# First projections two groups in flight with the folding behind them, and a last norm shared by three engines

## The chip, the cores and the metric

The kernel runs on one core of a Trainium2 chip. The metric is the device time of one execution in microseconds (us). A core has five engines that run side by side, each in the order of its own program: TensorE (PE, its weight loads PEld), VectorE (DVE), ScalarE (ACT), GpSimd (POOL) and SyncE (SP, which here issues nearly all DMAs). They wait for each other by semaphores.

## What is computed

The input `x` is 4 x 1024 x 128, float32. Four blocks follow each other, each with a residual: an attention whose queries and keys are divided by their norms, a six-node graph of attentions ("ffn"), a state-space scan, and the ffn again. Cut to what bears on the change:

```python
def _layernorm(x, axis=-1, eps=1e-05): return (x - mean) / sqrt(var + eps)
qkv = einsum('bnc,fc->bnf', x, qkv_w);  q, k, v = split(qkv, 3)
q = q / max(norm(q), 1e-12);  k = k / max(norm(k), 1e-12)      # over all 128 columns
attn = softmax((q / sqrt(8)) @ (k / sqrt(8)) / temperature);  out = (attn @ v) @ proj_w + proj_b
q = ew[c, 0] * (nodes[in_q] @ We[eq] + be[eq]); ...  o = _mha(q, k, v, Wq[c], Wk[c], Wv[c], Wo[c])
nodes[c] = act_w[c] * o + q
ffn(x) = _layernorm(nodes[5], eps=1e-6) * ln_g + ln_b
x = x + attn_a(_layernorm(x)); x = x + ffn(_layernorm(x)); x = x + scan(_layernorm(x)); x = x + ffn(_layernorm(x))
```

## The kernel before

`x` stays in SBUF for the whole run as `xres`, 32 tiles of 128 rows by 128 columns. Work outside the attentions goes in NG = 8 groups of four tiles (512 rows). Each stage is a `Phase`: its own tiles and semaphores, and a barrier of all engines at its end, so stages follow one another strictly. All orders are written out by hand; there is no scheduler. PSUM has eight banks of 512 columns.

The stages that the change touches are at both ends of the program:

- **Folding** (`fold_weights`): six nodes' raw weights (512 KB each) are loaded, each node takes six matmuls, of two passes each in the profile (L129 to L134), DVE scales the products into `wf`, six more matmuls (L137) and one addition (L160) give the last bias, and `wf` is stored to DRAM (L121), to be loaded by the ffn stages much later.
- **First projections** (`project_first`): `x` is loaded in one DMA (L238). Per group DVE takes mean and variance (L183 to L190), ACT the root (L196), DVE writes `xn` (L204) and adds the projection's bias to `xres` (L276). PE turns `xn` (L353), ACT copies the result to `xT` (L311), PE projects with 12 matmuls (24 passes, L361) into banks 1 to 3. ACT squares and sums (L316) and takes the norms (L320), DVE inverts them and writes `qkn`, and copies v out into `vt` (L290, L293). PE turns the heads (L374) and ACT copies them to `heads` (L332). SP stores both for the attention. PE may project group j + 1 only when DVE has emptied the banks of group j (`wait(pe, qkn_ready, j)`).
- **The last norm** (`between` with `out_dram`, tag "leave"): the last node is loaded as `nt` (L1256), PE turns it to rows (L1295) into one of two banks, DVE takes mean and variance (L1186 to L1193), ACT the root (L1198), DVE the inverse (L1202), then `scaled` = (node - mean) * gamma (L1360), then `xres` += `scaled` / deviation (L1368). POOL adds beta to `xres` beforehand (L1481). SP stores each group (L1270). The bank of group j is free when `scaled` of group j is written.

In the same function ScalarE normalises x for the other stages, from SBUF (`xn<-xres`, L1414).

Of the kernel before, what the change touches and what calls it, by code (L numbers as in the profile page):

```python
# [23 lines left out]
ALU = mybir.AluOpType  # L24
# [3 lines left out]
P = 128  # L28
# [3 lines left out]
NG = NT // 4  # L32
# [68 lines left out]
def fold_weights(nc, banks, wraw, scal, bias, wf_dram):  # L101

    with ExitStack() as ctx:
        ph = Phase(nc, ctx, "fold")
        raw = ph.sb("raw", [P, NODES, 8 * P])
        sc = ph.sb("sc", [P, NODES, 4])
        be = ph.sb("be", [P, NODES, 3])
        wf = ph.sb("wf", [P, NODES, WF_N])
        bv = ph.sb("bv", [P, NODES])
        bq = ph.sb("bq", [P, NODES])  # L110
        loaded, folded, vbias, cbias, cbias_out, stored = (ph.sem(n) for n in (
            "loaded", "folded", "vbias", "cbias", "cbias_out", "stored"))
        with nc.Block() as block:
            @block.sync
            def _(sp):
                for c in range(NODES):
                    sp.dma_start(raw[:, c, :], wraw[c]).then_inc(loaded, 16)
                sp.dma_start(sc[:, :, :], scal).then_inc(loaded, 16)
                sp.dma_start(be[:, :, :], bias).then_inc(loaded, 16)
                sp.wait_ge(cbias_out, 1)  # L120
                sp.dma_start(wf_dram.rearrange("c p n -> p c n"), wf[:, :, :]).then_inc(stored, 16)  # L121
                sp.wait_ge(stored, 16)

            @block.tensor
            def _(pe):
                pe.wait_ge(loaded, 16 * (NODES + 2))
                for c in range(NODES):
                    wek, wev, wq, wk, wv, weq = (raw[:, c, m * P:(m + 1) * P] for m in (1, 2, 3, 4, 5, 7))
                    nc.tensor.matmul(banks[:, c, 0:P], wek, wk, start=True, stop=True)  # L129
                    nc.tensor.matmul(banks[:, c, P:2 * P], wev, wv, start=True, stop=True)  # L130
                    nc.tensor.matmul(banks[:, c, 2 * P:3 * P], weq, wq, start=True, stop=True)
                    nc.tensor.matmul(banks[:, c, 386:387], wq, be[:, c, 0:1], start=True, stop=True)
                    nc.tensor.matmul(banks[:, c, 384:385], wk, be[:, c, 1:2], start=True, stop=True)
                    nc.tensor.matmul(banks[:, c, 385:386], wv, be[:, c, 2:3], start=True, stop=True).then_inc(folded, 1)  # L134
                pe.wait_ge(vbias, NODES)
                for c in range(NODES):
                    nc.tensor.matmul(banks[:, 6, c:c + 1], wf[:, c, WF_O:WF_O + P], bv[:, c:c + 1],  # L137
                                     start=True, stop=True).then_inc(cbias, 1)

            @block.vector  # L140
            def _(dve):
                dve.wait_ge(loaded, 16 * (NODES + 2))
                nc.vector.memset(wf[:, :, WF_BH + 1:WF_O], 0.0)
                nc.vector.memset(wf[:, :, WF_CB + 1:WF_N], 0.0)
                for c in range(NODES):
                    nc.vector.tensor_scalar(wf[:, c, WF_Q:WF_Q + P], raw[:, c, 0:P], sc[:, c, 0:1], None, ALU.mult)
                    nc.vector.tensor_scalar(wf[:, c, WF_O:WF_O + P], raw[:, c, 6 * P:7 * P], sc[:, c, 3:4], None, ALU.mult)
                    nc.vector.tensor_scalar(bq[:, c:c + 1], be[:, c, 0:1], sc[:, c, 0:1], None, ALU.mult)
                    dve.wait_ge(folded, c + 1)
                    nc.vector.tensor_scalar(wf[:, c, WF_QH:WF_QH + P], banks[:, c, 2 * P:3 * P], sc[:, c, 0:1], DH ** -0.5,  # L150
                                            ALU.mult, ALU.mult)
                    nc.vector.tensor_scalar(wf[:, c, WF_BH:WF_BH + 1], banks[:, c, 386:387], sc[:, c, 0:1], DH ** -0.5,
                                            ALU.mult, ALU.mult)
                    nc.vector.tensor_scalar(wf[:, c, WF_K:WF_K + P], banks[:, c, 0:P], sc[:, c, 1:2], None, ALU.mult)
                    nc.vector.tensor_scalar(wf[:, c, WF_V:WF_V + P], banks[:, c, P:2 * P], sc[:, c, 2:3], None, ALU.mult)
                    nc.vector.tensor_scalar(wf[:, c, WF_BK:WF_BK + 1], banks[:, c, 384:385], sc[:, c, 1:2], None, ALU.mult)
                    nc.vector.tensor_scalar(bv[:, c:c + 1], banks[:, c, 385:386], sc[:, c, 2:3], None,
                                            ALU.mult).then_inc(vbias, 1)
                dve.wait_ge(cbias, NODES)
                nc.vector.tensor_tensor(wf[:, :, WF_CB], banks[:, 6, 0:NODES], bq[:, :], ALU.add).then_inc(cbias_out, 1)  # L160

class Norm:


    def __init__(self, ph, name, eps):
        self.eps = eps
        self.stats = ph.sb(f"{name}_stats", [P, 4, 6])
        self.mean_var = ph.sb(f"{name}_mean_var", [P, 4, 2])  # L170
        self.var_eps = ph.sb(f"{name}_var_eps", [P, 4])
        self.dev = ph.sb(f"{name}_dev", [P, 4])
        self.rdev = ph.sb(f"{name}_rdev", [P, 4])
        self.stats_done = ph.sem(f"{name}_stats_done")
        self.aggr_done = ph.sem(f"{name}_aggr_done")
        self.var_ready = ph.sem(f"{name}_var_ready")
        self.dev_ready = ph.sem(f"{name}_dev_ready")
        self.rdev_ready = ph.sem(f"{name}_rdev_ready")

    def variance(self, nc, dve, tiles, j, past):  # L180

        for t in range(4):
            last = nc.vector.bn_stats(self.stats[:, t, :], tiles(t))  # L183
        last.then_inc(self.stats_done, 1)
        wait_apart(dve, past, (self.stats_done, j + 1))
        for t in range(4):
            last = nc.vector.bn_aggr(self.mean_var[:, t, :], self.stats[:, t, :])
        last.then_inc(self.aggr_done, 1)
        dve.wait_ge(self.aggr_done, j + 1)
        nc.vector.tensor_scalar(self.var_eps[:, :], self.mean_var[:, :, 1], self.eps, None,  # L190
                                ALU.add).then_inc(self.var_ready, 1)

    def root(self, nc, act, j):

        act.wait_ge(self.var_ready, j + 1)
        nc.scalar.activation(self.dev[:, :], self.var_eps[:, :], ACT.Sqrt).then_inc(self.dev_ready, 1)  # L196

    def apply(self, nc, dve, out, tiles, j):

        dve.wait_ge(self.dev_ready, j + 1)  # L200
        nc.vector.reciprocal(self.rdev[:, :], self.dev[:, :]).then_inc(self.rdev_ready, 1)
# [1642 lines left out]
```

## Time and profile before

| | us |
|---|---|
| median of three runs (lowest, highest) | 6106.34 (6105.9, 6107.55) |
| the profiled execution: its own time | 6105.6 |
| its span, first to last instruction | 6103.6 |
| PE busy / DVE / ACT / POOL | 5638.2 / 5129.5 / 4329.1 / 1444.1 |
| mean granted TensorE clock | 0.963 of 2.4 GHz |

The timeline is in us from the start of the span. A row of it gives start, time from the first to the end of the last instruction of the row, engine, line, operation, what is written and read, how many, and in brackets how long the engine had been idle and what ended that. Short instructions of one engine overlap by some 0.1 us, so a row's time is not its count times one's duration. A row of windows gives start and end, length, then busy time and count of PE, PEld, DVE, ACT and POOL, the granted clock, DMA share and GB/s. Lines are those of the kernel before.

### The profile page before, as it was taken

Reading aid. Unit: us, or ns where it says so; the run is one execution under the profiler, and the core shown is the slowest. Engines: PE = TensorE matmul, PEld = TensorE weight load, DVE = VectorE, ACT = ScalarE, POOL = GpSimd, SP = SyncE. Lnnn points to the kernel's source line nnn. Section 1 sums busy time; section 2 is a strip of 40 time slices with the busy share of each in tenths; the row PEclk is TensorE's granted clock in tenths of the full one; section 3 lists DMA queues with packets and bytes.
Section 4 is the critical chain, followed back from the end, with each engine's and each line's share of the span. In section 5 each row is a group of like instructions: output and inputs, shape, how many; then the busy total and the mean of one; then the engine's idle time right before and its main releaser. Section 6 shows DMA issues by size and latency. Waiting matters only on the chain. (4 is left out here: it accounts for less than half of the span.)

```text
span 6103.6 us, 105513 instructions
## 1 busy us (share of the span) xinstructions
PE 5638.2 (92%) x40004; PEld 1742.0 (29%) x40004; DVE 5129.5 (84%) x8768; ACT 4329.1 (71%) x5084; POOL 1444.1 (24%) x1659
## 2 busy tenths in 40 slices
PE   5799987999999999999996775999999999999996
PEld 4122222222222222222222332222222222222221
DVE  4899966888888888888875996888888888888885
ACT  2477774777777777777774554677777777777774
POOL 0122201212212212212204985212212212212211
PEclk8799997999999999999997997899999999999998
DMA  3222203222222122122112333222222122122121
GB/s 125 80 77 77 66 23 98 66 83 93 64 84 93 63 86 93 61 88 93 62 45 67 123 121 104 69 84 93 63 86 93 62 87 93 62 87 90 63 77 51
DMA packets 275289, 487.07 MB, mean 80 GB/s; under 512 B 82004, under 2 KB 103636, under 8 KB 273764
## 3 DMA queue, kind: packets, MB, share of 16 engines
q1 hardware_dynamic: 272868, 477.24, 24.6%
q8 instruction: 315, 5.16, 0.4%
q10 hardware_dynamic: 1920, 3.15, 0.2%
q14 instruction: 186, 1.52, 0.1%
HBM read 219.29 MB, written 48.91 MB: 44 GB/s over the span
## 5 line engine op out<-in xcount | busy, mean ns | idle before, releaser
L896 DVE TENSOR_REDUCE ffn_half_max<-banks 128x1 f32<-128x512 f32 x6144 | 3795.6, 679 | 545.4 <-PE banks L605 517.4
L735 ACT ACTIVATE ffn_probs<-banks 128x1024 f32<-128x1024 f32 x3072 | 2977.1, 1021 | 696.7 <-PE banks L622 675.1
L622 PE MATMUL banks<-ffn_q_stack,ffn_k_stack 64*128 64x512 bf16 (+1 forms) x12288 | 2434.8, 379 | 31.1 <-ACT ffn_probs L735 4.1
L605 PE MATMUL banks<-ffn_k_stack,ffn_q_stack 64*128 64x512 bf16 x6144 | 2154.8, 386 | 32.7 <-DMA ffn_q_stack<-ffn_q_parts 26.7
L634 PE MATMUL banks<-ffn_probs,ffn_v 128*32 128x512 f32 x12288 | 1635.6, 605 | 0.0
L622 PEld LDWEIGHTS banks<-ffn_q_stack,ffn_k_stack 64*128 64x128 bf16 (+1 forms) x12288 | 728.1, 94 | 1537.6 <-ACT ffn_probs L735 1044.3
L605 PEld LDWEIGHTS banks<-ffn_k_stack,ffn_q_stack 64*128 64x128 bf16 x6144 | 571.0, 94 | 900.7 <-DVE ffn_half_max L896 686.8
L867 POOL CAST ffn_max_parts<-ffn_negmax 128x16 bf16<-128x16 f32 x192 | 37.9, 198 | 2827.2 <-DVE ffn_negmax L901 2827.2
L896 DVE TENSOR_REDUCE first_half_max<-banks 128x1 f32<-128x512 f32 x1024 | 631.9, 679 | 43.9 <-PE banks L605 41.7
L735 ACT ACTIVATE first_probs<-banks 128x1024 f32<-128x1024 f32 x512 | 497.7, 1021 | 130.3 <-PE banks L622 127.9
L622 PE MATMUL banks<-first_q_stack,first_k_stack 64*128 64x512 bf16 (+1 forms) x2048 | 402.8, 380 | 10.0 <-ACT first_probs L735 3.6
L605 PE MATMUL banks<-first_k_stack,first_q_stack 64*128 64x512 bf16 x1024 | 365.4, 394 | 37.5 <-DMA first_q_stack<-first_q_parts 32.1
L634 PEld LDWEIGHTS banks<-ffn_probs,ffn_v 128*32 128x32 f32 x12288 | 242.0, 108 | 368.6 <-issue 366.9
L965 POOL TENSOR_TENSOR ffn_oT<-ffn_oT,ffn_rspread 128x512 f32<-128x512 f32 x96 | 122.2, 1273 | 745.1 <-DMA ffn_rspread<-reciprocals 655.5
L1713 DVE TENSOR_TENSOR_SCAN scan_hs<-banks,scan_bu 128x1024 f32<-128x1024 f32 x128 | 289.9, 2284 | 3.2
L634 PE MATMUL banks<-first_probs,first_v 128*32 128x512 f32 x2048 | 272.3, 604 | 0.0
L1616 PE MATMUL banks<-scan_hc,ident 128*128 128x512 f32 x512 | 258.4, 619 | 4.5 <-DVE xres L1693 4.2
L1663 ACT ACTIVATE banks<-scan_in_delta,scan_nega 128x1024 f32<-128x1024 f32 x128 | 143.1, 1118 | 166.4 <-DVE scan_hs L1713 162.9
L622 PEld LDWEIGHTS banks<-first_q_stack,first_k_stack 64*128 64x128 bf16 (+1 forms) x2048 | 121.8, 94 | 260.5 <-ACT first_probs L735 196.1
L768 ACT ACTIVATE ffn_max_rows<-banks 12x512 bf16<-12x512 f32 x192 | 112.7, 587 | 78.8 <-PE banks L583 78.8
L1741 POOL TENSOR_TENSOR scan_hc<-scan_hs,scan_c_sb 128x1024 f32<-128x1024 f32 x64 | 150.6, 2353 | 40.0 <-DVE scan_hs L1713 37.4
L1741 POOL TENSOR_TENSOR scan_hc<-scan_hs,scan_c_dma 128x1024 f32<-128x1024 f32 x64 | 150.6, 2352 | 7.1 <-DVE scan_hs L1713 7.1
(224 smaller groups left out, 3733.2 us busy)
## 6 DMA issues: line engine op xcount, KB each, us to landing
ffn_k_stack<-ffn_k_parts SPq DMA_DIRECT2D x576, 128.0 KB, 2.6
ffn_q_stack<-ffn_q_parts SPq DMA_DIRECT2D x560, 128.0 KB, 2.4
scan_c_dma<-scan_bc SPq DMA_DIRECT2D x64, 512.0 KB, 3.8
ffn_xk<-node_values SPq DMA_DIRECT2D x48, 512.0 KB, 4.6
ffn_xq<-node_values SPq DMA_DIRECT2D x48, 512.0 KB, 5.6
ffn_xv<-node_values SPq DMA_DIRECT2D x48, 512.0 KB, 7.2
ffn_oT<-ffn_ctx_sb SPq DMA_DIRECT2D x768, 32.0 KB, 2.0
ffn_xr<-node_values SPq DMA_DIRECT2D x48, 512.0 KB, 4.3
```

The source lines that it names most:

```text
L605: nc.tensor.matmul(a_bank(key), qs[pa][rows, 4 * b + pair, qb * P:(qb + 1) * P], ks[pa][rows, 4 * b + pair, half * HALF:(half + 1) * HALF] ...
L622: return nc.tensor.matmul(out[:, b, :], ks[p][rows, at, kb * P:(kb + 1) * P], qs[p][rows, at, (g % 2) * HALF:(g % 2 + 1) * HALF], start=ma ...
L634: mm = nc.tensor.matmul(banks[32 * j:32 * j + 32, PV_BANK, :], vs[p][:, kb, (g // 2) * 4 + j, :], probs[:, (4 * step + j) % RING, :], star ...
L735: nc.scalar.activation(probs[:, at:at + 2, :], b_banks(key), ACT.Exp).then_inc(s.b_taken, 1)
L768: nc.scalar.activation(max_rows[:, :], b_banks(key)[0:12, 0, :], ACT.Copy).then_inc(s.b_taken, 1)
L867: ns.tensor_copy(parts[0], src).then_inc(step, 1)
L896: nc.vector.tensor_reduce(half_max[:, g % 2, r % 2, (r % 8) // 2, b, r // 8:r // 8 + 1], a_bank(key), AX.X, ALU.max, negate=True).then_inc ...
L965: nc.gpsimd.tensor_tensor(oT[:, cols], oT[:, cols], rspread[:, cols], ALU.mult).then_inc(s.normed, 1)
L1616: mm = nc.tensor.matmul(banks[:, y_bank + half, :], ident[:, :], hc[g % 4][:, half * HALF:(half + 1) * HALF], start=(n == 0), stop=(n == N ...
L1663: nc.scalar.activation(decay[g % 2], scan["delta"][:, b * S:(b + 1) * S], ACT.Exp, scale=nega[:, n:n + 1]).then_inc(decay_ready, 1)
L1713: nc.vector.tensor_tensor_scan(hs[g % 3][:, :], decay[g % 2], bu[g % 3][:, :], 0.0, ALU.mult, ALU.add).then_inc(h_ready, 1)
L1741: nc.gpsimd.tensor_tensor(hc[g % 4][:, :], hs[g % 3][:, :], c_rows[:, :], ALU.mult).then_inc(hc_ready, 1)
```

## The change

`fold_weights` goes; its work moves into `project_first`. Loads come in the order x of group 0, projection weights, x of group 1, two small ones, x of groups 2 to 7, then the folding's. Most tiles of the projections are doubled, and q and k have two pairs of banks; v and the turned x have one bank each. ACT instead of DVE empties v's bank, in two instructions per group (`take_v`), and only then may PE project the next group. The heads are turned 128 wide (8 instead of 16 transposes) and copied in two instructions instead of four. POOL instead of DVE adds the projection's bias, fills constants, and scales two of the folding's weights. The folding's matmuls come after the last projection. The loops over groups are written out.

In the last norm ACT writes `scaled` = node / deviation - mean / deviation from PSUM (with two per-row operands), DVE multiplies a whole group by gamma in one instruction into `product`, and POOL adds it to `xres`. A bank is free when ACT has normalised it.

```diff
-def fold_weights(nc, banks, wraw, scal, bias, wf_dram):
...
+def project_first(nc, banks, xres, ident, x_dram, wqkv, temp_rows, proj_b, qk_dram, v_dram, wraw, scal, bias, wf_dram):
...
+        qk_bank, v_bank, x_bank, turn_bank = ((1, 2), (7, 0)), 3, 4, (5, 6)
+        fold_bank, sum_bank = (4, 3, 1, 2, 7, 0), 4
...
+                load_x(0)
+                sp.dma_start(wt[:, :], wqkv).then_inc(w_loaded, 16)
+                load_x(1)
...
+                    sp.dma_start(raw[:, c, :], wraw[c]).then_inc(raw_loaded, 16)
...
                 def project(j):
                     pe.wait_ge(xT_copied, j + 1)
-                    wait(pe, qkn_ready, j)
...
+                    wait(pe, qkn_ready, j - 1)
+                    wait(pe, v_out, j)
...
+                pe.wait_ge(w_loaded, 16)
+                for j in range(NG):
+                    turn_x(j)
+                    if j > 1:
+                        turn_heads(j - 2)
+                    project(j)
+                turn_heads(NG - 2)
+                pe.wait_ge(raw_loaded, 16 * (NODES + 2))
+                pe.wait_ge(xT_copied, NG)
+                fold(0)
+                pe.wait_ge(v_out, NG)
+                fold(1)
+                fold(2)
+                fold(3)
+                turn_heads(NG - 1)
+                fold(4)
+                fold(5)
+                pe.wait_ge(vbias, NODES)
+                pe.wait_ge(prepared, NODES)
+                for c in range(NODES):
+                    nc.tensor.matmul(banks[:, sum_bank, 400 + c:401 + c], wf[:, c, WF_O:WF_O + P], bv[:, c:c + 1],
+                                     start=True, stop=True).then_inc(cbias, 1)
...
+                for j in range(NG):
+                    normalise(j)
+                    if j + 1 < NG:
+                        variance(j + 1)
+                    if j > 0:
+                        scale_heads(j - 1)
+                scale_heads(NG - 1)
+                dve.wait_ge(raw_loaded, 16 * (NODES + 2))
+                for c in range(NODES):
+                    fold(c)
...
+                def take_v(j):
+                    at = j % 2
+                    wait(act, v_stored[at], 32 * (j // 2))
+                    for hg in range(2):
+                        op = nc.scalar.activation(
+                            vt[at][:, hg, :, :, 0:D1],
+                            banks[:, v_bank, :].rearrange("p (t c) -> p t c", c=C)[:, :, 64 * hg:64 * hg + 64].rearrange(
+                                "p t (h d) -> p t h d", d=D1), ACT.Copy)
+                    op.then_inc(v_out, 1)
...
+                ln.root(nc, act, 0)
+                act.wait_ge(temp, 1)
+                act.wait_ge(const, 4)
+                for j in range(NG):
+                    copy_turned(j)
+                    if j + 1 < NG:
+                        ln.root(nc, act, j + 1)
+                    if j > 0:
+                        norms(j - 1)
+                        take_v(j - 1)
+                    if j > 1:
+                        take_heads(j - 2)
+                norms(NG - 1)
+                take_v(NG - 1)
+                take_heads(NG - 2)
+                take_heads(NG - 1)
...
+                pool.wait_ge(loaded, 32)
+                for j in range(NG):
+                    pool.wait_ge(x_normed, j + 1)
+                    nc.gpsimd.tensor_tensor(x_rows(j), x_rows(j), pb[:, None, :].to_broadcast([P, 4, C]), ALU.add
+                                            ).then_inc(biased, 1)
...
-                    wait(pe, scaled_ready, j - 1)
+                    wait(pe, normed if out_dram is not None else scaled_ready, j - 1)
...
+                def scale_normed(j):
+
+                    at = j % 2
+                    dve.wait_ge(normed, j + 1)
+                    if j == 0:
+                        dve.wait_ge(const, 16)
+                    wait(dve, x_ready, j - 1)
+                    nc.vector.tensor_tensor(product[at][:, :, :], scaled[at][:, :, :],
+                                            gb[:, 0:1, :].to_broadcast([P, 4, C]), ALU.mult).then_inc(scaled_ready, 1)
...
-                        add(j)
+                        if more:
+                            node_ln.inverse(nc, dve, j + 1)
+                            node_ln.shifts(nc, dve, j + 1)
+                        scale_normed(j)
...
+                def normalise_node(j):
+                    act.wait_ge(node_ln.shift_ready, j + 1)
+                    wait(act, scaled_ready, j - 1)
+                    for t in range(4):
+                        op = nc.scalar.activation(scaled[j % 2][:, t, :], banks[:, node_bank[j % 2], t * P:(t + 1) * P],
+                                                  ACT.Identity, scale=node_ln.rdev[j % 2][:, t:t + 1],
+                                                  bias=node_ln.shift[j % 2][:, t:t + 1])
+                    op.then_inc(normed, 1)
...
+                        else:
+                            pool.wait_ge(scaled_ready, j + 1)
+                            pool.wait_ge(biased, j + 1)
+                            nc.gpsimd.tensor_tensor(x_rows(j), x_rows(j), product[j % 2][:, :, :], ALU.add
+                                                    ).then_inc(x_ready, 1)
```

The program's order shows what stands between what. First PE in the projections, before: the loop's body, where `xn` are the turned rows, `wt,xT` the projection and `qkn` the heads.

```order
L353 MATMUL banks<-ident,proj_xn 128x128 x4
L361 MATMUL banks<-proj_wt,proj_xT 128x128 x12
L374 MATMUL banks<-ident,proj_qkn 64x128 x16
L381 REGISTER_ALU
L381 COMPARE_AND_BRANCH
```

The same place on PE in the changed kernel, and the way into the folding:

```order
L178 MATMUL banks<-ident,proj_xn 128x128 x4
L197 MATMUL banks<-ident,proj_qkn 128x128 x8
L188 MATMUL banks<-proj_wt,proj_xT 128x128 x12
L197 MATMUL banks<-ident,proj_qkn 128x128 x8
L204 MATMUL banks<-proj_raw 128x128
L205 MATMUL banks<-proj_raw 128x128
```

The heads' transposes moved from behind the projection to the place ahead of it, and belong to the group two back; the folding has moved from ahead of all projections to behind them.

ScalarE in the same stage of the changed kernel, one group: copy of the turned x, root, squares, norm, v, heads.

```order
L301 ACTIVATE proj_xT<-banks 128x512
L1178 ACTIVATE proj_ln_dev<-proj_ln_var_eps 128x4
L307 ACTIVATE proj_square,proj_sumsq<-banks 128x128 x8
L311 ACTIVATE proj_norm<-proj_sumsq 128x8
L317 ACTIVATE proj_vt<-banks 128x32x8 x2
L327 ACTIVATE proj_heads<-banks,proj_tscale 128x512
L328 ACTIVATE proj_heads<-banks 128x512
```

The two instructions of L317 are new on this engine and stand behind eight squares and a norm of the same group.

In the last norm, VectorE before, one group (numbers are the two buffers):

```order
L1186 BN_STATS leave_node_ln_stats0<-banks 128x6 x4
L1190 BN_AGGR leave_node_ln_mean_var0<-leave_node_ln_stats0 128x2 x4
L1193 TENSOR_SCALAR leave_node_ln_var_eps0<-leave_node_ln_mean_var0 128x4
L1202 RECIPROCAL leave_node_ln_rdev1<-leave_node_ln_dev1 128x4
L1360 SCALAR_TENSOR_TENSOR leave_scaled1<-banks,leave_node_ln_mean_var1,leave_gb 128x128 x4
L1368 SCALAR_TENSOR_TENSOR xres<-leave_scaled1,leave_node_ln_rdev1,xres 128x128 x4
```

ScalarE in the last norm of the changed kernel, where before it had the roots alone:

```order
L1178 ACTIVATE leave_node_ln_dev0<-leave_node_ln_var_eps0 128x4
L1178 ACTIVATE leave_node_ln_dev1<-leave_node_ln_var_eps1 128x4
L1413 ACTIVATE leave_scaled0<-banks,leave_node_ln_shift0,leave_node_ln_rdev0 128x128 x4
L1178 ACTIVATE leave_node_ln_dev0<-leave_node_ln_var_eps0 128x4
L1413 ACTIVATE leave_scaled1<-banks,leave_node_ln_shift1,leave_node_ln_rdev1 128x128 x4
```

Each group's normalising stands behind the root of the next group. GpSimd in the last norm of the changed kernel, where before it had eight additions of beta in a row:

```order
L1491 TENSOR_TENSOR xres<-xres,leave_gb 128x512 x3
L1525 TENSOR_TENSOR xres<-xres,leave_product0 128x512
L1491 TENSOR_TENSOR xres<-xres,leave_gb 128x512
L1525 TENSOR_TENSOR xres<-xres,leave_product1 128x512
L1491 TENSOR_TENSOR xres<-xres,leave_gb 128x512
```

From the fourth on, each addition of beta has moved behind an addition of a product.

## Rows read from the trace of the kernel before

**Rows 1.** Busy time by stage, the projections (PEclk: granted clock)
```profile
41.61:160.12 118.51, 58.50 (x352) 55.27 (x352) 57.19 (x268) 43.24 (x185) 0.00 (x0) 0.83 0.41 126
```

**Rows 2.** Timeline of the folding: start, duration, engine, line, what, count
```profile
2.97 3.08 SPq L117 DMA_DIRECT2D fold_raw<-wraw_dram  x6
...
13.92 0.80 PE L129 MATMUL banks<-fold_raw 128*128 128x128 f32 x2 [13.92 <-DMA fold_be<-bias_dram]
...
28.88 0.57 PE L134 MATMUL banks<-fold_be,fold_raw 128*128 128x1 f32 x2
...
33.54 0.17 DVE L160 TENSOR_TENSOR fold_wf<-banks,fold_bq 128x6 f32<-128x6 f32 x1 [2.81 <-PE banks L137]
...
41.61 0.89 SPq L238 DMA_DIRECT2D xres<-x_dram  x1
```

**Rows 3.** Timeline of the first projection group
```profile
52.94 0.85 DVE L183 BATCH_NORM_STATS2 proj_ln_stats<-xres 128x6 f32<-128x128 f32 x4
...
59.35 4.50 PE L361 MATMUL banks<-proj_wt,proj_xT 128*128 128x128 f32 x24 [0.69 <-ACT proj_xT L311]
63.69 0.60 PE L353 MATMUL banks<-ident,proj_xn 128*128 128x128 f32 x4
...
63.89 0.28 ACT L316 ACTIVATE proj_square<-banks 128x128 f32<-128x128 f32 x1 [4.03 <-PE banks L361]
...
66.09 0.21 ACT L320 ACTIVATE proj_norm<-proj_sumsq 128x8 f32<-128x8 f32 x1
66.21 0.58 ACT L311 ACTIVATE proj_xT<-banks 128x512 f32<-128x512 f32 x1
```

**Rows 4.** Groups by line, 0 to 200 us: busy us, mean ns
```profile
L361 PE MATMUL banks<-proj_wt,proj_xT 128*128 128x128 f32 x192 | 37.9, 385 | 31.2 <-DVE proj_vt L293 30.5 <-ACT proj_xT L311 0.7
...
L290 DVE TENSOR_SCALAR proj_qkn<-banks,proj_rnorm 128x128 f32<-128x128 f32 x64 | 19.2, 340 | 1.3 <-DVE proj_rnorm L284 1.2
...
L276 DVE TENSOR_TENSOR xres<-xres,proj_pb 128x512 f32 (+1 forms) x8 | 5.5, 692 | 0.3
```

**Rows 5.** Timeline of the last projection group
```profile
141.97 1.91 PE L374 MATMUL banks<-ident,proj_qkn 128*64 128x128 f32 x16
...
142.17 0.28 ACT L316 ACTIVATE proj_square<-banks 128x128 f32<-128x128 f32 x1 [5.91 <-PE banks L361]
```

**Rows 6.** Timeline of the last norm's start: the node loads and first transposes
```profile
6059.16 0.33 SPq L1256 DMA_DIRECT2D leave_nt<-node_values  x1
...
6063.25 2.10 PE L1295 MATMUL banks<-ident,leave_nt 128*128 128x128 f32 x8 [8.47 <-DMA leave_nt<-node_values]
```

**Rows 7.** Timeline of ScalarE in the stage into the scan
```profile
3239.68 1.65 ACT L1414 ACTIVATE enter_scan_xn<-xres,enter_scan_x_ln_shift,enter_scan_x_ln_rdev 128x128 f32<-128x128 f32 x4
```

**Rows 8.** Timeline of the last norm while GpSimd adds beta
```profile
6063.60 9.90 POOL L1481 TENSOR_TENSOR xres<-xres,leave_gb 128x512 f32<-128x512 f32 x8 [14.50 <-DMA leave_gb<-ln_gb_dram]
...
6067.36 1.20 DVE L1193 TENSOR_SCALAR leave_node_ln_var_eps<-leave_node_ln_mean_var 128x4 f32<-128x4 f32 x1
...
6069.83 4.09 DVE L1368 SCALAR_TENSOR_TENSOR xres<-leave_scaled,leave_node_ln_rdev,xres 128x128 f32<-128x128 f32 x4
...
6073.85 0.88 DVE L1186 BATCH_NORM_STATS2 leave_node_ln_stats<-banks 128x6 f32<-128x128 f32 x4
```

**Rows 9.** Timeline of the last norm after that: one whole group, and the end
```profile
6077.85 0.89 DVE L1186 BATCH_NORM_STATS2 leave_node_ln_stats<-banks 128x6 f32<-128x128 f32 x4
...
6079.39 0.21 ACT L1198 ACTIVATE leave_node_ln_dev<-leave_node_ln_var_eps 128x4 f32<-128x4 f32 x1 [3.81 <-DVE leave_node_ln_var_eps L1193]
...
6080.73 1.09 PE L1295 MATMUL banks<-ident,leave_nt 128*128 128x128 f32 x4 [2.92 <-DVE leave_scaled L1360]
6081.86 0.89 DVE L1186 BATCH_NORM_STATS2 leave_node_ln_stats<-banks 128x6 f32<-128x128 f32 x4
...
6095.25 0.17 DVE L1193 TENSOR_SCALAR leave_node_ln_var_eps<-leave_node_ln_mean_var 128x4 f32<-128x4 f32 x1
...
6099.11 1.14 DVE L1368 SCALAR_TENSOR_TENSOR xres<-leave_scaled,leave_node_ln_rdev,xres 128x128 f32<-128x128 f32 x4
```

More of the change, by code:

```diff
@@ L97, in release @@
             self.nc.all_engine_barrier()
-def fold_weights(nc, banks, wraw, scal, bias, wf_dram):
+def project_first(nc, banks, xres, ident, x_dram, wqkv, temp_rows, proj_b, qk_dram, v_dram, wraw, scal, bias, wf_dram):
     with ExitStack() as ctx:
-        ph = Phase(nc, ctx, "fold")
+        ph = Phase(nc, ctx, "proj")
+        two = lambda n, shape: [ph.sb(f"{n}{k}", shape) for k in range(2)]
+        wt = ph.sb("wt", [P, 3 * C])
+        trow, tinv, tscale = (ph.sb(n, [P, 1]) for n in ("trow", "tinv", "tscale"))
+        pb = ph.sb("pb", [P, C])
+        xn, xT = two("xn", [P, 4, C]), two("xT", [P, HALF])
+        square = ph.sb("square", [P, 8, C])
+        sumsq, norm, norm_g, rnorm = (two(n, [P, 8]) for n in ("sumsq", "norm", "norm_g", "rnorm"))
+        qkn = two("qkn", [P, 4, 2, C])
+        vt = two("vt", [P, 2, 4, H, 2 * DH])
+        heads = two("heads", [P, 2, HALF])
         raw = ph.sb("raw", [P, NODES, 8 * P])
@@ L124, in _ @@
+                sp.wait_ge(cbias_out, 1)
+                sp.dma_start(wf_dram.rearrange("c p n -> p c n"), wf[:, :, :]).then_inc(wf_stored, 16)
+                for k in range(2):
+                    sp.wait_ge(v_stored[k], 32 * (NG // 2))
+                    sp.wait_ge(stored[k], 64 * (NG // 2))
+                sp.wait_ge(wf_stored, 16)
             @block.tensor
             def _(pe):
[L126 to L134, printed above, removed]
@@ L164 @@
[L164 to L201, printed above, removed]
-        dve.wait_ge(self.rdev_ready, j + 1)
-        for t in range(4):
-            last = nc.vector.tensor_scalar(out[:, t, :], tiles(t), self.mean_var[:, t, 0:1], self.rdev[:, t:t + 1],
-                                           ALU.subtract, ALU.mult)
-        return last
@@ L362, in project, with turn_heads @@
                                                   wt[:, m * C:(m + 1) * C], start=True, stop=True)
                     mm.then_inc(qkv_done, 1)
-                def group(j, last=False):
-                    if not last:
-                        turn_x(j + 1)
-                        project(j + 1)
-                    wait_apart(pe, loaded, (qkn_ready, j + 1), (heads_ready, j))
-                    for n in range(4):
-                        qk, hg = n // 2, n % 2
+                def turn_heads(j):
+                    pe.wait_ge(qkn_ready, j + 1)
+                    wait(pe, heads_ready, j)
+                    for qk in range(2):
@@ L1221, in between @@
             scaled = [ph.sb(f"scaled{k}", [P, 4, C]) for k in range(2)]
+            if out_dram is not None:
+                product = [ph.sb(f"product{k}", [P, 4, C]) for k in range(2)]
+                normed = ph.sem("normed")
             node_ln = RowNorm(ph, "node_ln", 1e-6)
@@ L1384, in _ @@
                     node_variance(0)
+                if out_dram is not None:
+                    node_ln.inverse(nc, dve, 0)
+                    node_ln.shifts(nc, dve, 0)
                 if add_node and x_ln:
```

307 lines of the change are left out of this document (133 added, 174 removed).

## The prediction

> **What bounds the kernel now.** I read the page first: DVE, PE and ACT are busy most of the span, but in the attentions, which the change leaves alone. It touches three stretches, all outside them. So the busy shares decide nothing here, and I went to the timeline of both ends of the run, then to the windows and groups of the projections. In each stretch the reader is to look for the chain in which one engine waits for another, because a stage begins only when the one before has ended.
>
> Folding: 2.97 to 41.61 us. It waits 10.95 us for loads, then PE takes six nodes from 13.92 to 29.45, 2.59 each, then from 29.45 to 41.61 come DVE's last scaling, the last matmuls, the store and the barrier, 12.16 [rows 2].
>
> Projections: 41.61 to 160.12, where the attention issues its first load [rows 1]. No engine is busy half of it, except PE and DVE, barely, and never together: the first squares start at 63.89, the last at 142.17, so a group takes 78.28 / 7 = 11.18 us [rows 3, 5]. It is a ring: project, squares and norm, DVE's scaling and v copies, project again. PE stood idle 30.5 us for DVE before projecting [rows 4].
>
> Last norm: one group takes 6077.85 to 6081.86, 4.01 us [rows 9]. DVE is busy nearly all of that.
>
> **The change part by part: the front.** In front of the projections stands no folding any more. The first x group is 256 KB, like a node load of the last norm, which went from issue at 6059.16 to its first transpose at 6063.25, 4.09 [rows 6]. Its rows are shorter (512 B), so it may take longer; whole, x took until 52.94, 11.3 after its issue, bounding it from above, and nothing much under 3 is thinkable. From 2.97 this gives 7.1. From there to the end of the first projection the same work is done as before, 52.94 to 63.85, 10.9 [rows 3]: first projection done at 18.0. GpSimd's four memsets of constants run during the load; ACT waits for them, DVE does not.
>
> The ring of the new order: PE may project group j + 1 when v's one bank is empty. That is ACT's last step for group j, and ACT comes to it only after it has copied the turned x of group j + 1, which PE turns only after projecting group j. So from the end of one projection: turn x, 0.44 (63.85 to 64.29) [rows 3]; handover 0.05, copy 0.58 and a root, of which 0.02 shows, together 0.65; eight squares up to the norm, 63.89 to 66.09, 2.20; the norm 0.12 until the next instruction starts [rows 3]; v; handover 0.05; project. The projection costs 37.9 / 8 = 4.74 [rows 4], a mean over both clock levels (granted 0.83 in this stage, [rows 1]); the first took 4.50. I take the mean, since PE's idle stretches stay of the same kind. v's two instructions of 256 elements have no row. A copy of 512 from PSUM takes 0.58 and a square of 128 takes 0.28 [rows 3], so 0.38 each, 0.70 for two overlapped; I take that. The bounds: 0.5, and 2.0 if the short runs of eight elements cost like eight squares. Sum: 0.44 + 0.65 + 2.20 + 0.12 + 0.70 + 0.05 + 4.74 = 8.90 against 11.18.
>
> What hides beside it: eight head transposes on PE (16 narrow ones took 1.91, four wide ones 0.60 [rows 3, 5], so 1.1), in the gap while ACT squares; the heads' copies on ACT, while PE projects; on DVE per group the scaling (19.2 / 8 = 2.4, [rows 4]), variance, inverse and `xn`, some 5.5 in all, with 0.7 us to spare; the bias on GpSimd. Without that cover DVE would be the next one late. SP issues the same six stores per group as before, now behind all loads, and nobody waits for them before the third group. Writing out the loops I cost at nothing.
>
> Seven rings: 18.0 + 62.3 = 80.3. Then the folding lies bare: eight transposes 1.1, four nodes 4 x 2.59, eight transposes 1.1 (the last q and k were ready long before), two nodes 2 x 2.59: 17.7. Scaling two weights on GpSimd ends earlier. Then the same tail as before, 12.2. The stage ends at 80.3 + 17.7 + 12.2 = 110.2 instead of 160.1: **-49.9 us**. So folding costs 30 us at the end where before it took 39 ahead, less an old tail of 18.0 after the last projection (142.1 to 160.1): the gain is not that folding is hidden, but one load wait, one barrier and the old tail that now overlap it, and the ring, 7 x 2.28 = 16.
>
> **The last norm.** Its new work on ACT has a near row: four instructions with two per-row operands, from SBUF, take 1.65 [rows 7]. From PSUM no row shows it. Bounds: 1.05, if they cost as four squares; 1.65 taken. The Trainium skill, ScalarE: Activation LUTs, section What ACT_TABLE_LOAD costs, gives 186 ns + 0.833 ns per element, some 93 ns more per pointer operand, and 93 ns of overlap; that would be 4 x 386 + 93 = 1.64 us, wherever the source lies, and the row agrees for SBUF. The low bound would leave the whole kernel 4 us faster than the row does.
>
> The bank is free later than before: PE turns group j + 1 when group j - 1 is normalised, and ACT does this behind the root of group j. The ring: stats start to root start 1.54 (6077.85 to 6079.39), root 0.21, normalise 1.65, handover 0.05, turn 1.09, handover 0.04 [rows 7, 9]: 4.58, against 4.01. DVE's load shrinks and does not matter.
>
> On top comes GpSimd. While it adds, some DVE instructions stand still: a 128x4 `var_eps`, 0.17 undisturbed, took 1.20, and four additions, 1.14 undisturbed, took 4.09; the statistics from PSUM took their usual 0.88 [rows 8, 9]. Now each product (0.69, as L276 [rows 4]) releases an addition and one of beta, 2 x 1.24 (9.90 / 8, [rows 8]). They run until 0.05 + 0.69 + 0.05 + 2.48 = 3.27 after normalising ended; `var_eps` of the next group is due at 0.05 + 1.09 + 0.04 + 1.33 = 2.51. It waits 0.76, in the five groups behind which a beta is left. The Trainium skill, SBUF — State Buffer, section Who interferes with whom, calls this an exclusive lock on a shared port pair for a whole instruction; it would forbid any saving from sharing the port, and the rows agree.
>
> The start: beta stops after three additions, at 67.3. Then `shift` is free, statistics and `var_eps` of group 1 end at 68.95, and root, normalise and turn take 3.1: third group's statistics at 72.05 instead of 73.85 [rows 8]. From there to the last root: 5 x 4.58 + 5 x 0.76 + 1.54 = 28.2, 100.3 against 95.45 [rows 9], +4.85. The end: 0.21 + 1.65 + 1.55 of ACT; the last product waits for GpSimd until 3.9 and takes 0.69; addition 1.26: 5.9 against 4.8 (95.45 to 6100.25, [rows 9]), +1.1. Together **+6.0 us**. Bounds: -2 (1.05 and no waits: 7 x -0.6, -3.8), +9 (also `shift` and product wait each time, 0.6 x 5).
>
> Sum: 6105.6 - 49.9 + 6.0 = 6061.7 for an execution like the profiled one; the median stands 0.7 above it: **6062**.
>
> **Rivals.**
> *The last norm loses nothing*, because betas are over early enough or ACT is quicker from PSUM. For it: PSUM costs are unknown; against it: the ring is one of waits. 6056. Chance 0.14.
> *The projection's ring is longer*, by v's emptying at 2.0: 7 x 1.3 = 9 more, 6071; the eight-element runs speak for it; that DVE reads and writes the same runs within its own stretch now speaks against. Or PE at 1.2 GHz throughout, 5.46 for a projection: 5 more. Chance 0.14.
> *The groups truly overlap*, bound by PE's own 4.74 + 0.44 + 1.1 = 6.3: 7 x 2.6 = 18 less, 6044. The wait for v's bank speaks against it: 0.05.
> *Slower.* The same place, v's emptying on the ring: from 0.70 + 43.9 / 7 = 7.0 us per group on the gain is gone, 64 short runs per instruction pair at 0.1 us each. At 9 us it gives 6120. No row is near this; 0.02.
> *The change does nothing*: the ring stays at 11.18 and the bare folding takes the rest; that needs 28 us more at the tail, 6106. 0.02.
> My forecast: 0.63.
>
> **The numbers.** A difference of 0.2% (12 us) is about what a measurement of this kernel can tell from none. The likeliest case's own range is 6056 to 6068. The range takes in the second and third case with their bounds: front -3.5 (projection at 4.4, v at 0.5, over seven rings -4) to +10, last norm -8 to +3, a load at 3 to 8 us: 6051 to 6075. Faster by more than 0.2% covers the first four cases, 0.96; same 0.02; slower 0.02.
>
> **What would show it.** First projection ending near 18, squares of later groups 8.9 apart, PE waiting for `vt` before a projection; six nodes' matmuls in one run after 80; the attention's first load near 110. In the last norm, statistics 5.3 apart in the middle, `var_eps` at 0.9 instead of 0.17, ACT's four instructions at 1.65, the last store 6 us later. The prediction fails if v's emptying costs over 1.5, if PE's clock falls in the bare folding (each node then near 3.1, +3), or if stores hold up `vt`.

## The result, and the profile after

| | before | after |
|---|---|---|
| median of three runs (lowest, highest), us | 6106.34 (6105.9, 6107.55) | 6047.61 (6047.59, 6050.56) |
| ratio with its 95% interval | | 0.9905 (0.9883 to 0.9927) |
| span of the profiled execution | 6103.6 | 6045.8 |
| start to the attention's first load | 160.12 | 99.83 |
| from there to the last norm's first node load | 5899.04 | 5899.99 |
| from there to the end | 44.44 | 45.98 |

The change makes the kernel 58.7 us faster. I forecast 44, and the time lies 3 us below my range: the forecast was wrong. The last three lines add up to the span of the profiled execution, and by them every run below is read. No kernel here touches the middle stage, yet it moved between 5895.1 and 5902.2 from run to run; so where two kernels differ by a few us, the stage decides, not the median.

The timeline of the changed kernel, PE from the projections (L188) into the folding (L204 to L209, one node):

```profile
11.40 4.38 PE L188 MATMUL banks<-proj_wt,proj_xT 128*128 128x128 f32 x24 [0.77 <-ACT proj_xT L301]
...
19.93 4.24 PE L188 MATMUL banks<-proj_wt,proj_xT 128*128 128x128 f32 x24 [3.72 <-ACT proj_vt L317]
...
72.93 4.32 PE L188 MATMUL banks<-proj_wt,proj_xT 128*128 128x128 f32 x24 [2.75 <-ACT proj_vt L317]
77.09 1.04 PE L197 MATMUL banks<-ident,proj_qkn 128*128 128x128 f32 x8
...
80.30 0.49 PE L204 MATMUL banks<-proj_raw 128*128 128x128 f32 x2 [0.94 <-ACT proj_vt L317]
...
81.66 0.47 PE L204 MATMUL banks<-proj_raw 128*128 128x128 f32 x2
...
87.62 0.36 PE L209 MATMUL banks<-proj_be,proj_raw 128*128 128x1 f32 x2
```

PE waits for `vt` before a projection, as forecast, and the ring (the closed chain of waits that sets the time of a group) is (72.93 - 11.40) / 7 = 8.79 us. But a node of the folding takes 81.66 - 80.30 = 1.36, where [rows 2] gave 2.59. Windows of the same stretch (projections; folding):

```profile
11.40:77.20 65.80, 45.10 (x269) 43.64 (x270) 34.68 (x159) 30.88 (x159) 17.24 (x25) 0.79 0.61 196
...
80.30:87.90 7.60, 7.60 (x68) 7.60 (x68) 7.60 (x38) 2.19 (x4) 0.00 (x0) 1.00 0.68 207
```

The timeline of the last norm after, one whole group in the middle, and the end:

```profile
6010.71 0.89 DVE L1166 BATCH_NORM_STATS2 leave_node_ln_stats<-banks 128x6 f32<-128x128 f32 x4 [0.55 <-PE banks L1278]
...
6012.05 0.70 DVE L1173 TENSOR_SCALAR leave_node_ln_var_eps<-leave_node_ln_mean_var 128x4 f32<-128x4 f32 x1
...
6012.90 1.49 ACT L1413 ACTIVATE leave_scaled<-banks,leave_node_ln_shift,leave_node_ln_rdev 128x128 f32<-128x128 f32 x4
...
6015.65 0.89 DVE L1166 BATCH_NORM_STATS2 leave_node_ln_stats<-banks 128x6 f32<-128x128 f32 x4 [0.55 <-PE banks L1278]
...
6036.96 0.21 ACT L1178 ACTIVATE leave_node_ln_dev<-leave_node_ln_var_eps 128x4 f32<-128x4 f32 x1 [2.81 <-DVE leave_node_ln_var_eps L1173]
...
6039.98 1.19 DVE L1363 TENSOR_TENSOR leave_product<-leave_scaled,leave_gb 128x512 f32<-128x512 f32 x1 [0.70 <-ACT leave_scaled L1413]
6041.25 1.26 POOL L1525 TENSOR_TENSOR xres<-xres,leave_product 128x512 f32<-128x512 f32 x1 [0.63 <-DVE leave_product L1363]
```

Statistics are 4.94 apart, against 4.01 in [rows 9]. `var_eps` takes 0.70 instead of 0.17, ACT's four instructions 1.49.

### The profile page after: what moved, and what is told of

Its sections match the earlier page's. It is cut to its first block and busy times, and to the rows that moved or that the text cites. A ratio compares the mean times of both kernels' runs of the same rounds, so it can differ in the third digit from the quotient of the medians.

```text
span 6045.8 us, 105057 instructions
## 1 busy us (share of the span) xinstructions
PE 5624.9 (93%) x39940; PEld 1729.4 (29%) x39940; DVE 5102.2 (84%) x8626; ACT 4335.4 (72%) x5116; POOL 1476.4 (24%) x1699
```

## The experiments

Stages as in the table above, in us; ratio against the kernel before in the same session.

| kernel | median | ratio (95%) | first load | middle | last norm |
|---|---|---|---|---|---|
| front_only | 6047.46 | 0.9904 (0.9888 to 0.9921) | 103.15 | 5900.07 | 42.98 |
| norm_only | 6108.79 | 1.0005 (0.9996 to 1.0015) | 161.38 | 5900.31 | 46.21 |
| v_first | 6043.02 | 0.9898 (0.9881 to 0.9914) | 95.62 | 5897.39 | 46.09 |
| norm_first | 6035.41 | 0.9886 (0.9870 to 0.9903) | 100.26 | 5896.44 | 35.20 |
| warm_fold | 6101.99 | 0.9992 (0.9982 to 1.0001) | 156.93 | 5899.80 | 43.37 |
| cold_fold | 6061.74 | 0.9924 (0.9907 to 0.9940) | 116.31 | 5901.02 | 46.17 |
| no_beta (one run) | 6047.82 | | 101.97 | 5901.22 | 42.81 |
| both_first | 6033.57 | 0.9879 (0.9862 to 0.9895) | 106.05 | 5895.11 | 35.24 |
| both_warm | 6032.56 | 0.9880 (0.9863 to 0.9896) | 97.39 | 5899.04 | 35.27 |
| three_orders | 6023.72 | 0.9867 (0.9850 to 0.9883) | 87.45 | 5898.82 | 35.23 |
| three_warm | 6022.42 | 0.9862 (0.9845 to 0.9878) | 87.41 | 5902.24 | 35.25 |

### Each half alone: front_only, norm_only

The changed kernel with `between` of before, and the kernel before with `between` of the changed one.

> The change without its last norm: the stage that ends the program is the old one. By the traces of before and after the front is worth 160.12 - 99.83 = 60.3 us (attention's first load) and the last norm costs +1.5 (44.44 against 45.98), so: 6106.3 - 60.3 + about 1 for what lay between = 6047 us, 1 to 2 us below or level with the full change. If the last norm were what made the change better than forecast, this would come out at 6050 or more.

> The kernel before with the new last norm alone. By the traces of before and after: +1.5 us, so 6108 us; the ring of statistics 4.94 us while beta additions are left. The forecast had +6.0 for it (6112). That the new last norm is a gain by itself would be under 6105.

The front is worth everything: first load 57 us earlier. The new last norm alone takes 46.21, the old one, in the changed kernel, 42.98. In the profile of before it took 44.44, but there the first node landed only 4.09 after its issue [rows 6]; in all twelve other profiles of this study the first transpose starts 2.52 to 2.81 after it, with the old norm and with the new. So the row was one slow load. In stage times, the new last norm takes 45.98 to 46.21 in the four profiles that have it unaltered (the changed kernel, norm_only, v_first, cold_fold), the old one 42.98 and 43.37 in the two without the slow load (front_only, warm_fold): it costs some 3 us. The median can't show that much: norm_only's interval takes in 1.

### Why a node of the folding costs half: warm_fold, cold_fold

If TensorE's clock makes the price of a node, it must move with the clock and with nothing else. warm_fold is the kernel before, with work for PE while it waits for the loads:

```diff
             def _(pe):
+                for _ in range(44):
+                    nc.tensor.matmul(banks[:, 7, 0:P], ident[:, :], ident[:, :], start=True, stop=True)
                 pe.wait_ge(loaded, 16 * (NODES + 2))
```

cold_fold is the changed kernel, with PE left idle just before the folding:

```diff
                 turn_heads(NG - 2)
+                turn_heads(NG - 1)
+                pe.wait_ge(heads_ready, NG)
                 pe.wait_ge(raw_loaded, 16 * (NODES + 2))
...
                 fold(3)
-                turn_heads(NG - 1)
```

> The kernel before, with 44 extra 128x128 matmuls (88 passes) of the identity on PE while the folding's loads are under way, into a bank that nothing reads. Theory: a pass takes 0.213 us at the low clock level and 0.11 at the high one, and the folding ran at the low one for all its 15.5 us although the trace has 1.00 there. Then the extra passes start at 0.213, fall to 0.11 within some us, and the six nodes follow at 1.34 us each instead of 2.59: 7.5 us less, 6099 us. Rival: the folding at the program's start is slow for its place (loads just landed, first use), whatever PE did before: 2.59 each, and the extra passes take 18.7 us, so 4 to 5 us more, 6111 us.

> The changed kernel, but PE turns the last heads ahead of the folding and waits until ScalarE has copied them, so that it stands idle some 6 us between the last projection and the folding. The folding starts about 7 us later. Theory of the clock: its nodes take 2.59 us again, at least until the clock rises: 6047.6 + 7 - 1 + up to 7.5, 6054 to 6062 us, and nodes of 2.59 in the timeline. Rival, behind the projections the folding is fast for its place: all nodes at 1.34, 6053 us.

The timeline of warm_fold, PE at the program's start (L127 are the added passes):

```profile
3.04 12.80 PE L127 MATMUL banks<-ident 128*128 128x128 f32 x88 [3.04 <-PEq L1763]
15.68 0.39 PE L131 MATMUL banks<-fold_raw 128*128 128x128 f32 x2
...
16.94 0.47 PE L131 MATMUL banks<-fold_raw 128*128 128x128 f32 x2
...
18.28 0.47 PE L131 MATMUL banks<-fold_raw 128*128 128x128 f32 x2
```

Nodes start 1.34 apart instead of 2.59, in the old order, at the program's start. Windows of 2 us among the added passes, an early and a later one:

```profile
5.00:7.00 2.00, 2.00 (x11) 2.00 (x11) 0.00 (x0) 0.00 (x0) 0.00 (x0) 1.00 1.01 401
9.00:11.00 2.00, 2.00 (x21) 2.00 (x20) 0.00 (x0) 0.00 (x0) 0.00 (x0) 1.00 1.00 408
```

The same passes went from 11 to 21 in 2 us while the record has 1.00 for both. Windows of six nodes' 72 passes, cold_fold first, then the kernel before:

```profile
88.78:104.30 15.52, 15.52 (x72) 15.43 (x72) 6.21 (x30) 0.00 (x0) 0.00 (x0) 0.50 0.27 95
```

```profile
13.92:29.45 15.53, 15.52 (x72) 15.44 (x72) 9.37 (x50) 0.00 (x0) 0.00 (x0) 1.00 0.00 0
```

The two take the same 15.52 us, 0.216 a pass, but the first stands in the record at a granted 0.50, which is 1.2 GHz, and the second at 1.00. So the price is the clock's: it went down in the old place and order, and up in the new ones. And the record at the program's start was wrong, in both kernels; the duration of a pass tells the level. This case's trace thus agrees with the Trainium skill, TensorE: Matmul & The Clock Gate, section Seeing it yourself, which warns that the trace's events of this clock can be unreliable.

cold_fold's first load came 16.5 us later than in the changed kernel: 7.4 from the slower passes (15.52 instead of about 8.1 for 72), some 3.5 from projections at the low level ahead of the folding (the last one began at 76.35 instead of 72.93), and the rest from the wait that I added. In warm_fold it came 3.2 earlier than before, and not the 7.5 that I had expected: PE's nodes were done at 23.8 instead of 29.45, but then DVE's scaling ended last, at 26.7 instead of 30.7.

### The clock at the folding's start: v_first, both_first, both_warm, three_orders, three_warm

The front of v_first and both_first is the same, ACT empties v's bank before the squares:

```diff
                     if j > 0:
-                        norms(j - 1)
+                        act.wait_ge(qkv_done, j)
                         take_v(j - 1)
+                        norms(j - 1)
```

both_first has also the new order of the last norm (below). both_warm adds 20 passes on `ident` behind the last projection. three_orders is both_first with `xn` of the next group ahead of the heads' scaling on DVE; three_warm has both.

```diff
+                normalise(0)
                 for j in range(NG):
-                    normalise(j)
                     if j + 1 < NG:
                         variance(j + 1)
+                        normalise(j + 1)
                     if j > 0:
                         scale_heads(j - 1)
```

> ScalarE empties v's bank ahead of the squares instead of behind them. If the ring through v's one bank sets the group time (8.79 us measured), eight squares and the norm, 2.3 us, leave it, until PE's own work (4.3 + 0.4 + 1.0 = 5.8) or DVE's and ScalarE's 5.5 binds: groups of about 6.5 us, 7 x 2.3 = 16 us less, 6032 us. Rival: DVE's work of each group is as near the limit, and only its 0.7 us of slack times 7 is won: 6043. Rival: no change, the wait is for something else: 6047.

> v's bank emptied ahead of the squares, and in the last norm normalising ahead of the next root. The two stages are apart, so the gains of each alone add: 6047.6 - 16 - 12 = 6020 us by the two rings; 6041 by the rivals.

> The two new ScalarE orders together, with 10 extra matmuls of the identity (20 passes) on PE between the last projection and the heads before the folding, where PE stood idle 1.6 to 2.4 us in the two kernels with these orders; one of them then folded at 1.34 us a node and the other, with the same front, at 2.56. Theory: only whether the clock fell in that gap told them apart. Then it folds at 1.34 here, the attention's first load is issued at about 96 us, and the whole is 6047.6 - 4 - 11 = 6032 us or a little less. Rival, chance or place decides: 2.56 again, first load near 106.

> As both_first, and VectorE normalises x of group j + 1 ahead of scaling the heads of group j - 1 instead of behind it. With v emptied early the group time fell only to 8.2 us, because the turn of x then waited for DVE, which stood behind the norms of an older group. If that is the ring, DVE's scaling (2.6 us) and ScalarE's squares (2.3) leave it and a group takes 6.0 to 6.5 us, bound by PE's and DVE's own work: 7 x 2 = 14 us less than with v emptied early alone, 6018 us if the folding stays at the high clock and 6026 if not. Rival: another wait of about 8 us stands behind it: 6032.

> As three_orders, with the 10 extra matmuls ahead of the folding: 6018 us whatever the clock would have done. If the clock falls nowhere in three_orders, these 20 passes change nothing or cost 1 to 2 us.

v_first: groups of 8.23 instead of 8.79 (12.34 to 69.98, seven of them), first load 4.2 us earlier. Timeline of its PE, one group:

```profile
25.19 0.66 PE L178 MATMUL banks<-ident,proj_xn 128*128 128x128 f32 x4 [3.17 <-DVE proj_xn L245]
...
27.46 2.92 PE L188 MATMUL banks<-proj_wt,proj_xT 128*128 128x128 f32 x24 [0.74 <-ACT proj_vt L317]
...
33.55 1.12 PE L178 MATMUL banks<-ident,proj_xn 128*128 128x128 f32 x4 [3.17 <-DVE proj_xn L245]
```

The wait for `vt` shrank from 2.85 to 0.74, so the ring was v's bank, but a wait for DVE of 3.17 took its place, and 4.6 us were won instead of 16: `xn` of the next group stood behind the scaling of q and k (2.16), which stood behind ACT's norm. three_orders takes `xn` out of that ring. Timeline of its PE:

```profile
24.58 1.09 PE L197 MATMUL banks<-ident,proj_qkn 128*128 128x128 f32 x8 [1.50 <-DVE proj_qkn L259]
26.85 2.92 PE L188 MATMUL banks<-proj_wt,proj_xT 128*128 128x128 f32 x24 [1.18 <-ACT proj_vt L318]
...
31.71 1.09 PE L197 MATMUL banks<-ident,proj_qkn 128*128 128x128 f32 x8 [1.50 <-DVE proj_qkn L259]
```

Groups are 7.13 us, not the 6.0 to 6.5 that I had expected, and each of PE's two waits is the heads' or v's. The first load comes at 87.45, another 8.2 before v_first's.

The same front gave 95.62 in v_first and 106.05 in both_first. Windows from the start of the last but one heads' transposes over 88 passes, v_first, then both_first:

```profile
75.00:84.80 9.80, 9.80 (x88) 9.76 (x88) 8.50 (x40) 3.57 (x12) 2.38 (x6) 1.00 0.92 305
```

```profile
75.60:94.00 18.40, 18.39 (x88) 18.35 (x88) 8.85 (x40) 3.11 (x8) 2.64 (x6) 0.51 0.63 191
```

Both are 16 transposes and six nodes. The timelines of PE at their start, of v_first, both_first and three_orders:

```profile
74.99 1.09 PE L197 MATMUL banks<-ident,proj_qkn 128*128 128x128 f32 x8 [1.63 <-DVE proj_qkn L259]
```

```profile
75.61 1.68 PE L197 MATMUL banks<-ident,proj_qkn 128*128 128x128 f32 x8 [2.35 <-DVE proj_qkn L259]
```

```profile
66.82 1.09 PE L197 MATMUL banks<-ident,proj_qkn 128*128 128x128 f32 x8 [2.23 <-DVE proj_qkn L259]
```

PE had been idle for 1.63 in the first and 2.35 in the second. Windows of both_first from the end of that gap:

```profile
75.61:75.90 0.29, 0.29 (x3) 0.29 (x4) 0.01 (x1) 0.26 (x3) 0.29 (x1) 1.00 1.01 205
75.90:76.20 0.30, 0.30 (x4) 0.30 (x3) 0.27 (x2) 0.30 (x2) 0.30 (x2) 0.58 0.88 198
76.20:94.00 17.80, 17.80 (x86) 17.75 (x84) 8.56 (x39) 2.54 (x5) 2.04 (x5) 0.50 0.61 190
```

The level was high through the gap and fell some 0.3 us after PE had taken up work again, and the eight transposes took 1.68, between the 1.09 of the high level and the 1.95 of the low one (at 87.18). In these runs the six nodes kept one level from the first to the last. But the length of the idle stretch doesn't tell which. three_orders idled 2.23 ahead of its transposes and kept the high level. In v_first the same 3.17 of idling stood ahead of 25.19, whose four transposes took 0.66, and of 33.55, whose four took 1.12. And in three_orders the projection at 55.36 stood behind only 1.18 of idling, as four had before it:

```profile
48.23 2.92 PE L188 MATMUL banks<-proj_wt,proj_xT 128*128 128x128 f32 x24 [1.17 <-ACT proj_vt L318]
...
55.36 4.54 PE L188 MATMUL banks<-proj_wt,proj_xT 128*128 128x128 f32 x24 [1.18 <-ACT proj_vt L318]
```

What decides stays open. both_warm put 2.40 us of passes into the gap, ran its nodes at 1.34, and issued the first load at 97.39; since v_first did the same without these passes, that doesn't show that they did it. In three_orders the extra passes were worth nothing (87.41 to 87.45). Nor does one profile stand for a kernel: both_first's four executions took 6030.56 to 6038.19, and the profiled one is the longest, with the lowest mean granted clock (0.962 against 0.964 and 0.965). Its low folding may be in this execution alone; its median is only 1.0 above both_warm's. The two gains taken alone, 4.6 and 12.2 us, would have made 6031 of both_first; it took 6033.6, where I had expected 6020 or 6041.

### The last norm: norm_first, no_beta

norm_first lets ACT normalise a group before it takes the root of the next; no_beta leaves GpSimd's eight additions of beta out of the last norm.

```diff
-                    if add_node and more:
-                        node_ln.root(nc, act, j + 1)
                     if out_dram is not None:
                         normalise_node(j)
+                    if add_node and more:
+                        node_ln.root(nc, act, j + 1)
```

```diff
-                    add_beta(0)
-                    add_beta(1)
+                    if scan:
+                        add_beta(0)
+                        add_beta(1)
...
-                        if j + 2 < NG:
+                        if scan and j + 2 < NG:
...
-                            pool.wait_ge(biased, j + 1)
```

> In the last norm ScalarE normalises group j ahead of the root of group j + 1. If the ring root, normalise, turn, statistics is what costs 4.9 us a group, two groups are then truly in flight, and DVE (2.7 us a group) or GpSimd (2 x 1.26) sets about 3.2 us: 7 x 1.7 = 12 us less, 6036 us. Rival: GpSimd holding up DVE's small instructions sets the time, then it stays near 4.5 a group: 6045.

> The last norm without its additions of beta (left out of the output). If GpSimd's addition of beta behind each product is what holds var_eps for 0.53 us a group, it takes 0.17 in every group, a group takes 4.4 instead of 4.94, and with the shift at the start free as well the stage is 3 to 3.5 us shorter, near 42.7 us. Rival: if GpSimd costs DVE nothing on the ring, it stays at 46.0.

norm_first, timeline of DVE and ACT, one group (L1187 is `shift`):

```profile
6009.87 0.89 DVE L1166 BATCH_NORM_STATS2 leave_node_ln_stats<-banks 128x6 f32<-128x128 f32 x4
...
6011.86 0.68 DVE L1187 SCALAR_TENSOR_TENSOR leave_node_ln_shift<-leave_node_ln_mean_var,leave_node_ln_rdev 128x4 f32<-128x4 f32 x1
...
6012.58 1.50 ACT L1413 ACTIVATE leave_scaled<-banks,leave_node_ln_shift,leave_node_ln_rdev 128x128 f32<-128x128 f32 x4 [0.96 <-DVE leave_node_ln_shift L1187]
6013.07 0.88 DVE L1166 BATCH_NORM_STATS2 leave_node_ln_stats<-banks 128x6 f32<-128x128 f32 x4
```

A group takes 3.20 instead of 4.94, the last norm 35.20 instead of 45.98. ACT no longer holds a group's normalising back until the next group's statistics are done. What is left is DVE, busy 2.83 of the 3.20 (6009.87 to 6013.07), with `shift` at 0.68 instead of 0.16 beside an addition of GpSimd. So the ring was what cost the time, and GpSimd's price stands beside it. Timeline of DVE in no_beta:

```profile
6013.55 0.89 DVE L1166 BATCH_NORM_STATS2 leave_node_ln_stats<-banks 128x6 f32<-128x128 f32 x4 [0.55 <-PE banks L1278]
...
6014.88 0.17 DVE L1173 TENSOR_SCALAR leave_node_ln_var_eps<-leave_node_ln_mean_var 128x4 f32<-128x4 f32 x1
```

The output of no_beta lacks ln_b in the last block. Without these additions `var_eps` is back at 0.17 and the last norm at 42.81: 3.2 us are what GpSimd's additions of beta cost this stage. The median doesn't show it, for the front and the middle came out 3.4 longer in that one run. Here the trace agrees with the Trainium skill, SBUF — State Buffer, section Who interferes with whom, by which GpSimd and VectorE shut each other out of a shared port pair.

## Why the prediction was wrong, and what in it was right

The way of the gain was as forecast, its size was not: the folding's nodes were priced at the wrong level of the clock, and two smaller terms were off the same way. By my sum the span had to shrink by 43.9 us; it shrank by 57.8, so 13.9 have to be found. Each step against the profile after:

- **The x load**, forecast 4.1: 2.6 (issued at 2.93, statistics at 5.53), **-1.6**; in the other kernels with this load the statistics start between 5.73 and 6.07. The term was mis-sized, from a row that turned out to be the slow load of its kind [rows 6], and my bound of 3 for it was too high as well. First projection done at 15.78 instead of 18.0, with 0.6 from the transposes and copies behind it.
- **The ring**, forecast 8.90 for seven groups: 8.79, **-0.8** in all. The chain is the one forecast: PE waits for `vt`, v's two instructions took 0.64 against 0.70. The clock makes the scatter of this term: the granted mean was 0.79 here, [rows 1] 0.83. Four kernels with the same front (the changed one, norm_first, no_beta, front_only) issued the first load at 99.83, 100.26, 101.97 and 103.15, and of their eight projections 1, 1, 2 and 3 took 5.46 or 5.49, while most others took 4.2 to 4.4.
- **The bare folding**, forecast 17.7: last projection done at 77.25, last node at 87.98, 10.7: **-7.0**. This is the step that failed: "two nodes 2 x 2.59" and "four nodes 4 x 2.59". A node took 1.34, and 7.4 of the miss are these six; the two sets of transposes took 0.6 less than my 2.2, and a wait of 0.94 for `vt` behind the first node, which my sum lacks, gives 0.9 back. The price came from [rows 2], where PE had done nothing before; its record shows the full clock, and I took it to be the full clock's price. warm_fold and cold_fold showed that it is the price at 1.2 GHz. I had even named PE's falling clock as a risk of +3, with 3.1 a node; in truth a node at the low level costs 2.56 to 2.59, I had priced the folding at that level already, and the surprise could only come from the other side. My range had no bound for it. [rows 2] held the hint: a pass took 15.53 / 72 = 0.216.
- **The tail**, forecast 12.2: 11.85, **-0.35**.
- **Middle**: +0.95, within what it moves by itself.
- **The last norm**, forecast +6.0: +1.5, **-4.5**. Of that 1.6 is [rows 6] again. The ring is 4.94 instead of 5.34: ACT from PSUM 1.49 instead of 1.65, the way from root to normalising 0.11 instead of 0.21, the wait of `var_eps` 0.53 instead of 0.76 (together 0.49, of which 0.09 went elsewhere); 0.40 over five groups, 2.0. The rest is the start (0.4) and the end (5.55 from the last root instead of 5.9; the last product did not wait for GpSimd's addition but ran beside it and took 1.19 instead of 0.69). Its mechanism was right: `var_eps` was held in five groups, as forecast, and without beta (no_beta) a group took 4.40 (6013.55 to 6017.95), where my sum without the wait was 4.58.

Together -2.2 - 0.8 - 7.0 - 0.35 + 0.95 - 4.5 = -13.9, where the first term is that of 15.78 against 18.0.

By the time, the rival of truly overlapping groups (6044) came nearest, but that is chance: its groups of 6.3 us are not there, the ring was 8.79. v_first and three_orders show that the order of ACT and DVE stood against them: with the same banks, groups fell to 7.13. The last norm that loses nothing did not come either (it lost 1.5, or 3 against an undisturbed load). My statement of the gain stands: of the 60.3 us in front, 16.7 are the ring (7 x 2.39), and the rest comes of one load wait, one barrier and one tail fewer, and of a folding that PE now does in half the time.

The best version is three_orders, with or without the extra passes: 6023.7 and 6022.4 us, 1.3% below the kernel before and 24 below the change (stages: 87.4 and 35.2 against 99.8 and 46.0).

## What to carry to other kernels

Before the price of a matmul is carried from one place to another, work out its time per pass and hold it against a place at each level of the clock; the record of the level alone isn't enough. Work moved behind a busy PE can cost half of what it did at the start, where PE had waited for loads, but one profile of a kernel doesn't promise it: both_first's folding ran at the low level in the same place. When a wait for a bank ends a ring, look first at what the emptying engine does ahead of it: here three exchanges of neighbouring lines were worth as much as 24 us, without another bank or instruction.

## What the runs showed of the hardware

- A stream of 72 passes that began at 1.2 GHz stayed there to its end, for 15.5 us without a pause (cold_fold, granted 0.50). In both_first the level fell 0.3 us into a stream of 88 passes and stayed low for the 18 us that were left. Half of a node's passes are one column wide. The same stream kept 2.4 GHz when it began there (v_first, 9.80 us, granted 1.00). No run here shows why neither changed.
- The level fell after PE had gone back to work, not in the gap ahead of it (both_first, granted 1.00 at 75.61 to 75.90 and 0.50 from 76.20; cold_fold, behind 4.27 us of idling, 1.00 at 86.00 to 86.20 and 0.50 from 86.40), and the same gap of 3.17 us was followed by either level (v_first).
- At the program's start the record read 1.00 while passes ran at 0.216 (the kernel before). In warm_fold full-width passes went from 11 to 21 in 2 us, and the nodes behind them ran at 0.11 a pass, the record at 1.00 throughout.
- While GpSimd added, DVE instructions of 4 columns that read and write SBUF took 0.68 to 0.70 us instead of 0.16 or 0.17 (`shift` in norm_first, `var_eps` in the changed kernel), and statistics from PSUM their usual 0.89.
- ScalarE's four instructions of 128 columns with two per-row operands took 1.49 to 1.50 from PSUM, and 1.65 from SBUF [rows 7].
